# A conditional attention block: layer norm folded into the weights, x transposed on the host, the gram matrix built the other way round

**Profiler page.** How to read it: one execution, slowest core, us unless ns; L and a number is a source line. 1 busy time by engine, 2 the same in 40 slices (tenths; PEclk the granted TensorE clock), 3 DMA queues, 4 the chain that set the end, 5 groups by cost and what they waited for, 6 DMA issues and landing times.

```text
span 544.5 us, 8400 instructions
## 1 busy us (share of the span) xinstructions
PE 490.8 (90%) x2416; PEld 389.2 (71%) x2416; DVE 446.6 (82%) x708; ACT 252.9 (46%) x491; POOL 315.8 (58%) x332
## 2 busy tenths in 40 slices
PE   4987999999788689899989999999997899899996
PEld 3766788877555368777768878888765678688775
DVE  5789988879878967899985688888697896799995
ACT  5864333324334434766642333333232443766662
POOL 2477854446545540788883245444475991488883
PEclk9999999999878999999989999999997999899999
DMA  8611111002022310133332111110100000033333
GB/s 258 208 40 40 38 39 39 19 1 77 2 77 77 116 40 1 56 119 116 116 117 78 59 58 39 39 39 20 39 1 1 0 0 1 1 117 116 116 120 112
DMA packets 19393, 34.70 MB, mean 64 GB/s; under 512 B 2572, under 2 KB 2600, under 8 KB 19368
## 3 DMA queue, kind: packets, MB, share of 16 engines
q1 hardware_dynamic: 19352, 34.38, 19.7%
q10 hardware_dynamic: 16, 0.00, 0.0%
HBM read 25.99 MB, written 8.39 MB: 63 GB/s over the span
## 4 chain that ended last, share of the span: by engine, by line
PE 45%; DVE 31%; issue 10%; POOL 8%; ACT 3%; DVEq 2%; DMA 0%; POOLq 0%; ACTq 0%
PE PS L1071 13%; PE PS L1073 12%; PE PS L1072 12%; PE PS L1077 5%; DVE z L1015 4%; DVE bn_parts L1008 4%; DVE z L1004 3%; DVE ek_high L887 3%; DVE ek_low L889 3%; POOL mean_var L410 3%; POOL rstd L412 3%; DVE k L882 1%; DVE zT_low L896 1%; DVE eq L919 1%; DVE mean_var L1010 1%
## 5 line engine op out<-in xcount | busy, mean ns | idle before, releaser
L390 POOL TENSOR_TENSOR z_low<-z,z_high 128x512 fp32r<-128x512 f32 x32 | 49.7, 1555 | 41.4 <-ACT z_high L562 41.4
L1071 PE MATMUL PS<-z_high,ek_high 128*128 128x512 f32 x128 | 56.0, 438 | 16.4 <-DVE ek_low L889 13.9
L681 ACT ACTIVATE z<-PS,filmB,filmA 128x128 f32<-128x128 f32 x128 | 48.1, 456 | 47.5 <-PE PS L1077 46.4
L355 POOL TENSOR_TENSOR exp_q<-exp_q,rq 128x512 f32<-128x512 f32 x28 | 29.4, 1050 | 69.6 <-DVE rq L756 69.6
L1071 PE MATMUL PS<-Wo_high,ek_high 128*128 128x512 f32 x128 | 53.0, 414 | 1.4 <-DVE ek_low L1040 1.0
L1071 PE MATMUL PS<-Wk_high,zT_high 128*128 128x512 f32 x128 | 53.9, 421 | 0.1
L1072 PE MATMUL PS<-z_low,ek_high 128*128 128x512 f32 x128 | 52.9, 413 | 0.0
L1073 PE MATMUL PS<-z_high,ek_low 128*128 128x512 f32 x128 | 52.9, 413 | 0.0
L1071 PE MATMUL PS<-Wq_high,zT_high 128*128 128x512 f32 x128 | 52.8, 413 | 0.0
L495 ACT ACTIVATE exp_q<-eq 128x512 f32<-128x512 f32 (+1 forms) x32 | 20.2, 632 | 68.6 <-PE PS L1077 50.0
L1073 PE MATMUL PS<-Wk_high,zT_low 128*128 128x512 f32 x128 | 51.2, 400 | 0.0
(11 more groups left out here) (150 smaller groups left out, 1321.8 us busy)
## 6 DMA issues: line engine op xcount, KB each, us to landing
xs<-in_x SPq DMA_DIRECT2D x62, 256.0 KB, 2.7
out<-z SPq DMA_DIRECT2D x32, 256.0 KB, 2.0
z<-in_L_cond_film_emb_W SPq DMA_DIRECT2D x8, 256.0 KB, 2.8
k<-in_L_cond_film_emb_W SPq DMA_DIRECT2D x8, 256.0 KB, 3.1
k<-in_L_cond_Wk SPq DMA_DIRECT2D x4, 256.0 KB, 4.4
k<-in_L_cond_Wq SPq DMA_DIRECT2D x4, 256.0 KB, 7.2
eq<-in_L_cond_Wv SPq DMA_DIRECT2D x1, 1024.0 KB, 8.0
eq<-in_L_cond_film_out_W SPq DMA_DIRECT2D x1, 1024.0 KB, 8.3
```

The lines of the kernel that those rows point to most:

```text
L355: g.tensor_tensor(heads(es[:, :]), heads(es[:, :]), per_head(rq[:, u, :]), ALU.mult).then_inc(en_ready, 1)
L390: g.tensor_tensor(z_l[:, u, :], z32[:, i, :], z_h[:, u, :].bitcast(F32), ALU.subtract).then_inc(zl_ready, 1)
L681: a.activation(s32[:, u, c * P:(c + 1) * P], PS[:, 6, c * P:(c + 1) * P], ACT.Silu, bias=filmB[:, c, b:b + 1], scale=filmA[:, c, b:b + 1]) ...
L1071: nc.tensor.matmul(out_ps, lh, rh, start=start, stop=False)
```

**Timings so far.**

| | before |
|---|---|
| times of 3 runs | 541.8, 544.52, 545.0 us (median 544.52) |
| profiled execution, its span | 544.5 us |
| TensorE busy | 490.8 us (90%) |
| VectorE busy | 446.6 us (82%) |
| GpSimd busy | 315.8 us (58%) |
| ScalarE busy | 252.9 us (46%) |
| moved by DMA | 34.70 MB |

**Reference program.**

```python
xn = _layernorm(x, norm_scale, norm_bias)
q = xn @ Wq + bq
k = xn @ Wk + bk
v = xn @ Wv + bv
mask = (src_mask == 1)[:, :, None]
k = jnp.where(mask, -jnp.inf, k)
v = jnp.where(mask, 0.0, v)
...
q = jax.nn.softmax(q, axis=-1)
k = jax.nn.softmax(k, axis=2)
attn = jnp.einsum('bhse,bhsd->bhed', k, v)
y = jnp.einsum('bhtd,bhed->bhte', q, attn)
y = y.transpose(0, 2, 1, 3).reshape(B, T, D)
emb_out = jax.nn.silu(emb) @ film_emb_W + film_emb_b
scale, shift = jnp.split(emb_out, 2, axis=-1)
h = _layernorm(y, film_norm_scale, film_norm_bias) * (1.0 + scale[:, None, :]) + shift[:, None, :]
h = jax.nn.silu(h) @ film_out_W + film_out_b
return x + h
```

**Patch.** The host passes x a second time, transposed by tiles. The weights of K, Q and V are scaled by the norm's scale and have the mean over their rows subtracted once at the start, so x needs no mean subtracted; the factor 1/std of each row is applied when K and Q leave PSUM. The tile of transposed x is split as it arrives. K runs six tiles ahead of Q; the last six tiles of Q are done around and behind the gram stage, the next batch's first six of K in the output stage. The gram product has x as weights and exp(K) as the moving operand; the high part of exp(K) comes straight from a second exponential on ScalarE, the high part of x from ScalarE, both low parts from VectorE. The result needs no transposes; it is multiplied by Wv in plain fp32. Q's transposed exponentials stay fp32 and are multiplied by the heads' matrices in plain fp32; 1/sum is applied when y leaves PSUM. The normalisation of y moves from VectorE to ScalarE, with its shift made on GpSimd. All loops are unrolled, and the 13 idle multiplications ahead of the output stage are gone.

The core of the diff (TensorE's part, then that of the other engines):

```diff
-            def transpose_z(b, i, u):
-                pe.wait_ge(z_ready, b * TILES + i + 1)
-                need(pe, zTl_ready, b * TILES + i - 1)
-                transposes(4 + u, z_at(b, i, u)).then_inc(t_done, 1)
...
+            def project_k(g):
+                pe.wait_ge(xl_s, g + 1)
+                need(pe, k_evac, g - 1)
+                u = g % RING
+                for c in range(C):
+                    cols = slice(c * P, (c + 1) * P)
+                    if g == 0:
+                        pe.wait_ge(klo_s, c + 1)
+                    last = three(PS[:, g % 2, :], XT[:, u, 0, cols], XT[:, u, 1, cols], Wh["k"][:, c, :],
+                                 Wl["k"][:, c, :], c == 0, c == C - 1)
+                last.then_inc(k_done, 1)
+
+            def project_q(g):
+                need(pe, q_evac, g - 1)
+                if g % T < 2:
+                    need(pe, o_s, g // T * T)
+                u = g % RING
+                for c in range(C):
+                    cols = slice(c * P, (c + 1) * P)
+                    if g == 0:
+                        pe.wait_ge(qlo_s, c + 1)
+                    last = three(PS[:, 2 + g % 2, :], XT[:, u, 0, cols], XT[:, u, 1, cols], Wh["q"][:, c, :],
+                                 Wl["q"][:, c, :], c == 0, c == C - 1)
+                last.then_inc(q_done, 1)
...
+            def gram(g):
+                i, u = g % T, g % 2
+                pe.wait_ge(gxl_s, g + 1)
+                pe.wait_ge(ekl_s, g + 1)
+                for j in range(C):
+                    cols = slice(j * P, (j + 1) * P)
+                    if g == 0 and j == 2:
+                        pe.wait_ge(film_ready, 2)
+                    last = three(PS[:, 4 + j, :], XE[:, u, cols], XE[:, 2 + u, cols], XE[:, 4 + u, :], XE[:, 6 + u, :],
+                                 i == 0, i == T - 1)
+                last.then_inc(g_done, 1)
...
-                def attend(i, u):
-                    pe.wait_ge(eTl_ready, n0 + i + 1)
-                    need(pe, y_evac, n0 + i - 1)
-                    for j in range(C):
-                        if isinstance(i, int) and i < 2:
-                            pe.wait_ge(r_ready, C * b + j + 1)
-                            if j < 2:
-                                pe.wait_ge(r32_s, C * b + (4 if i else 2))
-                        y_ps = y_bank(u)[:, j // 2, j % 2, :, :]
-                        nc.tensor.matmul(y_ps, zT_h[:, u, j, :], R_hl[:, j, :, :], start=True, stop=False)
-                        last = nc.tensor.matmul(y_ps[:, 0, :], zT_l[:, u, j, :], R_hl[:, j, 0, :], start=False,
-                                                stop=True)
-                    last.then_inc(y_done, 1)
...
+            def attend(g):
+                i = g % T
+                pe.wait_ge(te_kept, g + 1)
+                need(pe, y_evac, g - 1)
+                if i == 0:
+                    pe.wait_ge(r_s, g // T + 1)
+                for j in range(C):
+                    cols = slice(j * P, (j + 1) * P)
+                    last = nc.tensor.matmul(PS[:, 6 + g % 2, cols], eT[:, i, cols], R32[:, cols], start=True, stop=True)
+                last.then_inc(y_done, 1)
...
-                def z_low(i, u):
-                    pool.wait_ge(zh_ready, n0 + i + 1)
-                    g.tensor_tensor(z_l[:, u, :], z32[:, i, :], z_h[:, u, :].bitcast(F32),
-                                    ALU.subtract).then_inc(zl_ready, 1)
...
+            def xt_low(g):
+                pool.wait_ge(xh_s, g + 1)
+                g_.tensor_tensor(XT[:, g % RING, 1, :], xTs[:, g % STAGE, :], XT[:, g % RING, 0, :].bitcast(F32),
+                                 ALU.subtract).then_inc(xl_s, 1)
...
+            def rstd_y(g):
+                u = g % YRING
+                pool.wait_ge(mv2_s, g + 1)
+                g_.tensor_tensor(mv2[:, u, 1:2], mv2[:, u, 1:2], eps_c[:, :], ALU.add).then_inc(ve2_s, 1)
+                pool.wait_ge(ve2_s, g + 1)
+                g_.tensor_tensor(rs2[:, u:u + 1], mv2[:, u, 1:2], half_pow[:, :], ALU.pow).then_inc(rs2_s, 1)
+                pool.wait_ge(rs2_s, g + 1)
+                g_.tensor_scalar(nm2[:, u:u + 1], mv2[:, u, 0:1], rs2[:, u:u + 1], -1.0, ALU.mult,
+                                 ALU.mult).then_inc(nm2_s, 1)
...
+            def exp_k(g):
+                act.wait_ge(ks_s, g + 1)
+                need(act, g_done, g - 1)
+                a.activation(XE[:, 4 + g % 2, :], k32[:, g % T, :], ACT.Exp).then_inc(ekh_s, 1)
+                a.activation(k32[:, g % T, :], k32[:, g % T, :], ACT.Exp).then_inc(ek_s, 1)
...
+            def norm_y(g):
+                u = g % YRING
+                act.wait_ge(nm2_s, g + 1)
+                a.activation(y32[:, u, :], y32[:, u, :], ACT.Identity, bias=nm2[:, u:u + 1],
+                             scale=rs2[:, u:u + 1]).then_inc(yn_s, 1)
...
-                def y_norm(i, u):
-                    need(dve, ts_done, n0 + i - 1)
-                    dve.wait_ge(rstd2_ready, n0 + i + 1)
-                    v.tensor_scalar(yn[:, u, :], y32[:, u, :], mv[:, u, 0:1], rstd[:, u:u + 1], ALU.subtract,
-                                    ALU.mult).then_inc(yn_ready, 1)
...
+            def gram_xl(g):
+                n = g // T * 2 * T + T + g % T
+                dve.wait_ge(gxh_s, g + 1)
+                v.scalar_tensor_tensor(out=XE[:, 2 + g % 2, :], in0=xs[:, n % STAGE, :], scalar=rs[:, g:g + 1],
+                                       in1=XE[:, g % 2, :].bitcast(F32), op0=ALU.mult,
+                                       op1=ALU.subtract).then_inc(gxl_s, 1)
+
+            def ek_low(g):
+                dve.wait_ge(ek_s, g + 1)
+                v.tensor_tensor(XE[:, 6 + g % 2, :], k32[:, g % T, :], XE[:, 4 + g % 2, :].bitcast(F32),
+                                ALU.subtract).then_inc(ekl_s, 1)
...
+            def y_out(g):
+                u = g % YRING
+                dve.wait_ge(y_done, g + 1)
+                dve.wait_ge(rq_s, g + 1)
+                need(dve, ts_done, g - YRING + 1)
+                v.tensor_tensor(heads(y32[:, u, :]), heads(PS[:, 6 + g % 2, :]), per_head(rq[:, g, :]),
+                                ALU.mult).then_inc(y_evac, 1)
+
+            def y_stats(g):
+                u = g % YRING
+                dve.wait_ge(y_evac, g + 1)
+                v.bn_stats(bst2[:, g % 2, :], y32[:, u, :]).then_inc(bst2_s, 1)
+                dve.wait_ge(bst2_s, g + 1)
+                need(dve, yn_s, g - YRING + 1)
+                v.bn_aggr(mv2[:, u, :], bst2[:, g % 2, :]).then_inc(mv2_s, 1)
...
+                transposes(0, colbuf[:, :]).then_inc(mt2, 1)
+                project_q(n0 + T - LAG + 1)
+                transpose_e(n0 + T - LAG)
+                pe.wait_ge(te_kept, n0 + T - LAG)
+                gram(n0)
+                gram(n0 + 1)
+                transpose_e(n0 + T - LAG + 1)
+                for i in range(2, T):
+                    gram(n0 + i)
+                project_q(n0 + T - LAG + 2)
+                pe.wait_ge(acc_s, n0 + T)
...
+                    last = nc.tensor.matmul(PS[:, 0, j:j + 1], colbuf[:, j * P:(j + 1) * P], ones[:, 0:1], start=True,
+                                            stop=True)
+                last.then_inc(den_done, 1)
+                project_q(n0 + T - LAG + 3)
+                transpose_e(n0 + T - LAG + 2)
+                pe.wait_ge(diag_s, b + 1)
+                nc.tensor.matmul(PS[:, 0, :], ones[:, :], diag, start=True, stop=True).then_inc(rb_done, 1)
+                pe.wait_ge(gta_s, 2 * (b + 1))
+                pe.wait_ge(gtv_s, 2 * (b + 1))
+                pe.wait_ge(vmid_s, C)
+                for j in range(C):
...
+                        last = nc.tensor.matmul(PS[:, 4, cols], Wv[:, c, cols], gt[:, c, cols], start=c == 0,
+                                                stop=c == C - 1)
+                last.then_inc(at_done, 1)
+                project_q(n0 + T - 2)
+                transpose_e(n0 + T - LAG + 3)
+                project_q(n0 + T - 1)
+                transpose_e(n0 + T - 2)
+                attend(n0)
+                attend(n0 + 1)
+                transpose_e(n0 + T - 1)
+                attend(n0 + 2)
+                if b + 1 < B:
+                    pe.wait_ge(te_kept, n0 + T)
+                    pe.wait_ge(rb_s, b + 1)
+                    project_k(n0 + T)
+                attend(n0 + 3)
+                pe.wait_ge(r1_s, b + 1)
+                transpose_y(n0)
+                if b + 1 < B:
+                    project_k(n0 + T + 1)
+                transpose_y(n0 + 1)
+                for i in range(T):
+                    if i + YRING < T:
+                        attend(n0 + i + YRING)
+                    if i + 2 < T:
+                        transpose_y(n0 + i + 2)
+                    project_out(n0 + i)
+                    if b + 1 < B and i >= T - EARLY + 2:
+                        project_k(n0 + T + i - (T - EARLY))
```

(224 more changed lines are left out.)

1511 lines of the change are left out of this document (541 added, 970 removed).

**After the run.** The kernel now needs 7.7% more time.

| | before | after |
|---|---|---|
| median time | 543.87 us | 585.34 us |
| all runs | 541.8 to 545.0 us | 585.09 to 586.26 us |
| ratio after / before, 95% interval | | 1.0765 (1.0734 to 1.0795) |
| profiled span | 544.5 us | 584.5 us |
| mean granted TensorE clock | 0.975 | 0.915 |

The account below looks back on a forecast made before the run. TensorE was taken to bound most of the time, but not alone. Start 14, projections 2 x 96 with 11, gram and transition 2 x 60, output 2 x 68, end 8: about 480, with overlap 478 us, 460 to 503 in 8 of 10.

Parts of the forecast that it names:

- slower at 4%: Whole kernel: chance 0.04 that the change makes it slower, against 0.94 for faster by over 1% and 0.02 for within 1%.
- projections 2 x 96 with 11 for FiLM and weight means, start 14: Start and projection stages: 14 us for the start, 96 us per batch for projections, 11 us for FiLM and weight means.
- The way to slower that the prediction named: All stages: GpSimd becomes slowest through next-batch splits and fixed-order waits, plain fp32 multiplications cost double; 555 us, slower 0.04.
- the forecast's 4.2 us step: Output stage: the step falls from 4.4 to about 4.2 us as normalisation leaves VectorE, with GpSimd as next limit.
- The 15 us of x's transposes: Projection stage: removing the transposes of normalised x saves 32 times 0.455, about 15 us of TensorE.
- Gram stage and transition: Gram stage and the transition after it, in both batches: estimated at 2 x 60 us.
- The 50 us that it was to bring: Gram stage: step falls near 2.75 us and late Q tiles fill waits, gaining 50 us or so in both batches together.
- output 2 x 68, end 8: Output stages and kernel end: 68 us for each batch's output stage, 8 us for the end.
- the 6 to 10 us forecast for the output stage: Output stage: total gain of 6 to 10 us from moving the normalisation, 1.33 us a tile, off VectorE.

**Why the prediction was wrong.**

It forecast 478 us and had slower at 4%; the time is 585.34 us against 543.87.

**The main cause of the measured outcome** is the order of the work in batch 0's late projection steps, which closes a ring of waits: the multiplications of FiLM (a part of them in each of these eight steps) stand ahead of Q's product on TensorE and wait for the last piece of GpSimd's step, whose first piece waits, through Q's maximum on VectorE, for the Q product of the step before. A second ring lies beside it: the loads of x stand behind the FiLM loads in one queue that waits for the same GpSimd pieces. One step goes once round TensorE, VectorE and GpSimd, 13.88 us for 6.87 us of TensorE work (28 x 0.229 + 0.455). With FiLM behind Q and its loads two steps later, the same work in another order, the kernel took 536.52 us: 49 us less than the change as it stands, more than the 41 by which it was slower. With FiLM behind Q alone it took 562.9 us, with the loads alone 584.24: two rings in parallel, of which the slower one shows, and both must be opened.

**The step that failed: "projections 2 x 96 with 11 for FiLM and weight means, start 14".** These are sums of TensorE durations, 121 us for batch 0's start and projections, as if TensorE never waited. Until all K and ten of the sixteen Q products are done the sum has 101 us (14 + 16 x 2.75 + 10 x 3.2 + 11); measured were 183.0. The 82 us between them are most of the miss of 107: 49 came back with both rings open, 8.7 more with the weights prepared on VectorE, and where the other 24 lie no run shows. Batch 1, where no FiLM and no preparation lie between, shows that the durations themselves were right: 5.92 us a step, close to the 5.95 of the sum (24 x 0.229 + 0.455). The price of FiLM's multiplications was counted, its place in the order was not. The kernel's text showed it: the lists of three engines had only to be followed once round, from Q's product to the next Q product.

**A smaller part of the same step: preparing the weights.** Centring Wq and Wv was charged as TensorE time. In fact the additions for the means, of 1.26 to 1.71 us each, stand in GpSimd's list between the low parts of transposed x that K's products need, and TensorE waits for them in its own fixed order; for the sum over Wq it waits 9.28 us, until 36.98 (timeline of the kernel after):

```profile
30.77 1.27 POOL L278 TENSOR_TENSOR eT<-eT,k 128x512 f32<-128x512 f32 x1
31.99 1.71 POOL L278 TENSOR_TENSOR eT<-eT 128x512 f32<-128x512 f32 x1
33.67 1.26 POOL L261 TENSOR_TENSOR xT_split<-xT_in,xT_split 128x512 fp32r<-128x512 f32 x1
...
35.67 1.26 POOL L278 TENSOR_TENSOR eT<-eT,k 128x512 f32<-128x512 f32 x1
...
36.98 2.08 PE L976 MATMUL PS<-eT,mean_w 128*128 128x512 f32 x2 [9.28 <-POOL eT L278]
```

With these sums and Wq's low part on VectorE the kernel took 573.2 us, 12 us less; on top of both opened rings 8.7 us less, 527.86 us.

**The way to slower that the prediction named: GpSimd as the slowest engine in all stages, with plain fp32 multiplications at double cost, 555 us.** GpSimd's fixed order was right, its load was not: in the lost stretch it was busy 41.8 of 107 us, and nearly the same work in another order fits into 57. The fp32 multiplications cost what was counted: the eight instructions of one tile's attention product take 0.89 us on the chain; the forecast's 4.2 us step had left 1.0 for them (4.2 less 2.75 less 0.455).

**The gains that were forecast.** The output step was to fall from 4.4 to 4.2 us; it is 4.10 (attention products at 297.65, 301.75 and 305.85 us). The 15 us of x's transposes are seen in the shorter step of batch 1, 5.92 us against 6.41 before. Gram stage and transition were to take 60 us a batch. From K's maximum (its search ends when all of a batch's K products are done) to the first attention product the trace shows 79.4 us (183.04 to 262.40) and 78.6 (422.84 to 501.41); less the six late Q products that lie there, 6 x 3.2 = 19.2 us, that is 60.2 and 59.4: this term came out. The 50 us that it was to bring are too many all the same: the kernel before took 92.9 and 72.6 us there (to its first attention products at 211.68 and 462.70), with 36 multiplications of late Q products in them (8.2 us), so 38 us were won.

**A second term that failed: "output 2 x 68, end 8".** From K's maximum in batch 0 to the end the kernel before took 425.7 us, the kernel after 401.5: 24 us is all that the change brings outside batch 0's projections. For 478 us the time up to K's maximum would have had to be 76 us, and the forecast's own sum for that part is 101: some 25 us of the miss lie behind the rings, and they lie in the two output stages. Their points (timeline of the kernel after; L937 is an attention product, L854 with Wk the first projection step of batch 1, L854 with Wo the first output product):

```profile
262.40 1.95 PE L937 MATMUL PS<-attnT,eT 128*128 128x128 f32 x16
...
364.13 0.39 PE L854 MATMUL PS<-Wk_high,xT_split 128*128 128x512 f32 x1
...
501.41 1.95 PE L937 MATMUL PS<-attnT,eT 128*128 128x128 f32 x16
...
517.21 0.78 PE L854 MATMUL PS<-Wo_high,pair_split 128*128 128x512 f32 x1
```

Batch 0's output stage takes 101.7 us, 85.2 without the six K products in it (6 x 2.75), and batch 1's with the end 83.1: 168 us where the sum had 144. The steps were right, but sixteen of them are 66 us of the 83.1. The stage's start was not counted: in batch 1 15.8 us pass from the first attention product to the first output product (11.8 in the kernel before), and in them TensorE waits 5.3 us at one place for the normalisation that moved to ScalarE. So the 6 to 10 us forecast for the output stage are not seen in batch 1, where stage and end took 81.8 us before and 83.1 after. That the start is what costs is read from these rows; no run changed it.

**The low clock** followed from the idle time and did not make the steps long. TensorE is idle 5.0 us in each step ahead of FiLM's multiplications, and the next nine start 0.42 us apart, the level of 1.2 GHz, before the pace returns to 0.23, the level of 2.4 GHz (timeline, a few of these starts):

```profile
111.57 0.63 PE L854 MATMUL PS<-Wq_high,xT_split 128*128 128x512 f32 x1
...
111.99 0.63 PE L855 MATMUL PS<-Wq_low,xT_split 128*128 128x512 f32 x1
...
114.25 0.40 PE L855 MATMUL PS<-Wq_low,xT_split 128*128 128x512 f32 x1
...
114.48 0.40 PE L856 MATMUL PS<-Wq_high,xT_split 128*128 128x512 f32 x1
```

With the idle time filled by multiplications without use the clock was granted at 0.98 and the kernel took 572.35 us: 13 us back, the step still 12.54 us. The Trainium skill, page "TensorE: Matmul & The Clock Gate", section "Wait — 56ns, not 53.3ns?", gives 426.7 ns from start to start for 512 columns at the lower level; the trace agrees (four starts from 111.57 to 112.85 us, 0.427 each).

**Why GpSimd's ready work does not pass the piece that waits.** The high part that the low part of transposed x needs is ready at 117.16 us (it starts at 116.54 and takes 0.62), but the low part starts at 118.63, behind the subtraction that begins at 117.62. The Trainium skill, page "TensorE: Matmul & The Clock Gate", section "Architectural detail: the array is 16× 32×32, not 1× 128×128", calls the queue of each GpSimd processor strict first in, first out; the trace agrees, with 118.63 behind 117.62 us.

**What to carry to other kernels.**

When a change lays several chains through the same engines, follow one step once round before adding up durations: from each wait to what signals it, and back along that engine's list to its own first wait; if the way leads back to the start, its length is the step, however idle the engines are. In this profile the ring showed as three engines waiting for one another at the same period, none over 66% busy, and the granted clock low as a consequence (0.76). Load queues belong to the ring too: here a load that waited for a buffer held the loads behind it in its queue. And when opening one ring gives less than its share, look for a second one just below it. A stage's price is its start as well as its steps: the output stage's steps came as forecast, and its start was missing from the sum.

**What the runs showed of the hardware.**

Two things had not been expected. GpSimd's 1/std of one column a tile took 566 ns in the mean of the kernel before, but 1.06 to 1.09 us in the lost steps (0.55 at 43.64 us, 1.09 at 120.13), so that a one-column piece weighs as much in the ring as a whole subtraction of 512 columns (1.05 us). In the kernel after it is long, 0.97 to 1.09 us, in 15 of 32 tiles, those of batch 1's steps of 5.92 us among them. Each of these 15 starts 0.06 to 0.17 us behind the start of VectorE's masked maximum of K (L594, 0.74 us, at 120.07 for the one at 120.13); none of the 17 short ones starts while that instruction runs. That the two engines disturb each other there is argued from this and was not tried. And the order of work moved the mean granted clock by four hundredths with the same multiplications: 0.915 in the kernel after, 0.958 with both rings open.
